# Attention on TensorE: transposing the last tile's probabilities ahead of the value products

## What was changed

In each step of a head the block that transposes the probabilities of tile `a - 1` moves from behind the half of the value products to ahead of it. Its waits move with it: for the exponential of tile `a - 1` and for the copy of tile `a - 2` (`pt_ready`). No instruction is added or removed, and the other engines' programs are the same.

```diff
--- before.py
+++ after.py
@@ -880,6 +880,16 @@
                             v_transposes(g, 1)
                         if a == 2:
                             v_transposes(g, 2)
+                        if 0 <= a - 1 < NT:
+                            t = a - 1
+                            q, u = divmod(t, 2)
+                            pe.wait_ge(s["exped"], NT * g + t + 1)
+                            if t:
+                                pe.wait_ge(s["pt_ready"], NT * g + t)
+                            for k in range(NT):
+                                last = pe.transpose(ps_t3[0:TR, k, 0:TR], S[0:TR, t % 2, k * TR:(k + 1) * TR],
+                                                    ident[0:TR, 0:TR])
+                            last.then_inc(s["probs_t"], 1)
                         if 0 <= a - 3 < NT:
                             q, half = divmod(a - 3, 2)
                             if a == 3:
@@ -893,16 +903,6 @@
                                           k == 0, k == NT - 1)
                             if half:
                                 last.then_inc(s["pv"], 1)
-                        if 0 <= a - 1 < NT:
-                            t = a - 1
-                            q, u = divmod(t, 2)
-                            pe.wait_ge(s["exped"], NT * g + t + 1)
-                            if t:
-                                pe.wait_ge(s["pt_ready"], NT * g + t)
-                            for k in range(NT):
-                                last = pe.transpose(ps_t3[0:TR, k, 0:TR], S[0:TR, t % 2, k * TR:(k + 1) * TR],
-                                                    ident[0:TR, 0:TR])
-                            last.then_inc(s["probs_t"], 1)
                         if a == 1:
                             pe.wait_ge(s["v_ready"], 3 * g + 2)
                             project(ps_vT[2], 2, 2).then_inc(s["vproj"], 1)
```

## What the kernel has to compute

```python
def _sparse_attention(x, src, dst, wq, bq, wk, bk, wv, bv, wo, bo):
    N, D = x.shape
    H, Dh = (NUM_HEADS, D // NUM_HEADS)
    q = (x @ wq + bq).reshape(N, H, Dh) * Dh ** (-0.5)
    k = (x @ wk + bk).reshape(N, H, Dh)
    v = (x @ wv + bv).reshape(N, H, Dh)
    scores = jnp.einsum('ehd,ehd->eh', q[src], k[dst])
    smax = jax.ops.segment_max(scores, src, num_segments=N)
    ex = jnp.exp(scores - smax[src])
    denom = jax.ops.segment_sum(ex, src, num_segments=N)
    attn = ex / denom[src]
    out = jax.ops.segment_sum(attn[:, :, None] * v[dst], src, num_segments=N)
    return out.reshape(N, D) @ wo + bo
```

## The kernel as it stood

| | |
|---|---|
| time, median of 3 runs | 2675.08 us (2672.85 to 2681.23) |
| profiled execution: its own time | 2676.25 us |
| profiled execution: its span | 2674.4 us |
| mean granted TensorE clock | 0.958 |
| TensorE matmul busy | 2365.0 us, 88% |
| VectorE busy | 1232.4 us, 46% |
| ScalarE busy | 697.9 us, 26% |
| probability transposes, L903 | x1600, 200.4 us |
| exponentials, L658 | x160, 214.2 us, 1339 ns each |
| copies of transposed probabilities, L670 | x160, 194.6 us, 1216 ns each |

### Profiler output for the unedited kernel

How to read it: one execution, slowest core, us unless ns; L and a number is a source line. 1 busy time by engine, 2 the same in 40 slices (tenths; PEclk the granted TensorE clock), 3 DMA queues, 4 the chain that set the end, 5 groups by cost and what they waited for, 6 DMA issues and landing times. The chain is left out here.

```text
span 2674.4 us, 37861 instructions
## 1 busy us (share of the span) xinstructions
PE 2365.0 (88%) x12852; PEld 1821.1 (68%) x12853; DVE 1232.4 (46%) x2585; ACT 697.9 (26%) x1015; POOL 466.9 (17%) x504
## 2 busy tenths in 40 slices
PE   1778599999989999998999998999999588899898
PEld 0677388886568888557888765888865455555564
DVE  7888644334543333555333455433345343443342
ACT  0111244442124444113444411444421000000000
POOL 5556550000000000000000000000000344443441
PEclk9988699999999999999999998999999799999999
DMA  1211010012000003000000300000051333433331
GB/s 23 85 28 29 3 15 12 12 45 67 20 25 12 4 12 99 19 22 21 12 12 0 108 16 25 13 12 12 30 176 42 116 106 102 114 105 87 98 116 43
DMA packets 84557, 126.72 MB, mean 47 GB/s; under 512 B 20233, under 2 KB 45867, under 8 KB 84249
## 3 DMA queue, kind: packets, MB, share of 16 engines
q1 hardware_dynamic: 63033, 71.78, 9.1%
q0 software_dynamic: 21376, 53.14, 7.5%
HBM read 109.10 MB, written 18.08 MB: 48 GB/s over the span
## 5 line engine op out<-in xcount | busy, mean ns | idle before, releaser
L741 PE MATMUL ps<-hbuf 128*125 128x125 bf16 (+2 forms) x5200 | 738.3, 299 | 129.7 <-DMA hbuf<-x_dram,idx 51.2
L741 PEld LDWEIGHTS ps<-hbuf 128*125 128x125 bf16 (+2 forms) x5200 | 653.8, 183 | 247.6 <-issue 101.3
L1264 DVE CUSTOM_DVE_ANT_0 hbuf<-ps,arena 125x1250 f32<-125x1250 f32 x160 | 233.4, 1459 | 335.2 <-PE ps L741 335.2
L658 ACT ACTIVATE hbuf<-hbuf,small 125x1250 f32<-125x1250 f32 x160 | 214.2, 1339 | 340.7 <-DVE small L1269 340.7
L549 POOL MEMSET arena<- 128x4608 f32 x1 | 3.9, 3940 | 1652.2 <-PE ps L741 1652.2
L741 PE MATMUL ps<-y_hi,w_hi 128*128 128x500 f32 (+1 forms) x576 | 213.5, 371 | 12.9 <-DVE y_lo L1193 10.7
L564 POOL DMA_INDIRECT hbuf<-x_dram,idx x200 | 191.3, 956 | 173.6 <-PE ps L741 117.5
L670 ACT ACTIVATE hbuf<-ps 125x1250 f32<-125x1250 f32 x160 | 194.6, 1216 | 45.3 <-PE ps L903 44.4
L741 PE MATMUL ps<-y_hi,w_lo 128*128 128x500 f32 (+1 forms) x576 | 205.6, 357 | 0.0
L741 PE MATMUL ps<-y_lo,w_hi 128*128 128x500 f32 (+1 forms) x576 | 205.6, 357 | 0.0
L903 PEld LDWEIGHTS ps<-ident,hbuf 125*125 125x125 f32 x1600 | 196.9, 188 | 6.7
(11 more groups left out here) (183 smaller groups left out, 2872.4 us busy)
## 6 DMA issues: line engine op xcount, KB each, us to landing
xs<-x_dram SPq DMA_DIRECT2D x4, 2500.0 KB
x_dram<-xs SPq DMA_DIRECT2D x40, 250.0 KB
w<-in_L_gnn_m_w SPq DMA_DIRECT2D x8, 1024.0 KB
arena<-in_L_gnn_bases SPq DMA_DIRECT2D x8, 1024.0 KB, 13.6
hbuf<-in_L_gnn_wq SPq DMA_DIRECT2D x16, 256.0 KB
hbuf<-in_L_gnn_wk SPq DMA_DIRECT2D x16, 256.0 KB
hbuf<-in_L_gnn_wv SPq DMA_DIRECT2D x16, 256.0 KB
w<-in_L_gnn_wo SPq DMA_DIRECT2D x4, 1024.0 KB
```

The lines of the kernel that those rows point to most:

```text
L658: act.activation(S[0:TR, t % 2], S[0:TR, t % 2], ACT.Exp, bias=nmx[:, t:t + 1], scale=SCALE, accum_out=den[:, t:t + 1]).then_inc(s["exped" ...
L741: return pe.matmul(o_, l_, r_, start=start, stop=stop)
L1264: dve.tensor_tensor_reduce(out=S[0:TR, t % 2], in0=ps_s[0:TR, 0:N], in1=Lb[:, t, :], scale=1.0, scalar=-3.0e38, op0=ALU.add, op1=ALU.max, ...
```

## On the chip

The kernel now needs 0.58% more time.

| | before | after |
|---|---|---|
| time, median | 2676.88 us of 6 runs (2672.85 to 2681.23) | 2692.12 us of 6 runs (2684.35 to 2699.42) |
| profiled execution: span | 2674.4 us | 2691.7 us |
| mean granted TensorE clock | 0.958 | 0.956 |

The ratio is 1.0058, 95% interval 1.0039 to 1.0076: slower, by 15.2 us between the medians.

The account below looks back on a forecast made before the run. TensorE was taken to set the pace in the attention stage. The forecast was 2675.1 us plus 12 x 1.45 = 17.4 us for step 10, nothing for the last heads: 2692.5 us, range 2686 to 2698.

Parts of the forecast that it names:

- full steps: Steps 4 to 9: the copy ends at 596.11, before the value products start at 596.54, so these steps stay as they are.
- step 3 keeps its wait of 0.60 us: Step 3 of a head: transposes and value products wait for the same copy anyway, so the stall of 0.60 us stays.
- in step 10 TensorE stands for 1.45 us: Step 10, without score products: transposes placed first start at 541.98 instead of 540.53, after the copy of tile 8.
- the sum: Step 10: copy of tile 8 ends at 541.84, plus 0.14, gives 541.98; minus 540.53 gives 1.45 us.
- the stall is the whole loss: 12 of the 16 heads have a next-head projection, which follows 1.45 us later: 12 x 1.45 = 17.4 us.
- nothing gives it back: Behind step 10: all that comes next hangs on TensorE, so the 1.45 us per head stays lost.
- the last head of a block counts nothing: Same hole and a later product, some 0.7 us more or less, before a DMA wait, 4 times, 11.4 us in total.
- ScalarE's copies, asked for earlier: Steps 3 to 9: each some 0.15 us shorter, 112 steps, about 17 us back, 2675 us; chance of within 0.3% 0.07.
- the clock might give a part back: Value products run under a clock or queue that returns part of the gap, no size given; chance of within 0.3% 0.07.

## Review

### Why the prediction was right

The cause of the outcome: in step 10 of a head, which has no score products, the transposes moved ahead of the value products reach their wait for ScalarE's copy of tile 8 before that copy has ended, because it still reads the PSUM banks that they write; TensorE idles 1.16 us there and the next head's projection starts 1.4 us later, 12 times. The 12 heads are 16.6 us longer, and the kernel went from 2676.9 to 2692.1 us. With the old order put back in that step alone, and the new one kept in all others, the kernel took 2676.8 us against 2676.7 us before; with the new order in that step alone it took 2698.5 us.

Point by point:

- That full steps stay as they are, because the copy ends before the transposes can start: right. The stretch from step 3 to step 9 is 31.13 to 31.15 us before and 31.09 to 31.13 us after.
- That step 3 keeps its wait of 0.60 us, only for another instruction: right; the wait for the copy is 0.60 us before the transposes now, and was 0.60 us before the value products.
- That in step 10 TensorE stands for 1.45 us until the copy of tile 8 is done: right in kind, a little high in size. It stands for 1.32 us. The time from the end of the copy to the transposes was taken from step 3 as 0.14 us and is 0.14 us (546.19 to 546.33). But the sum took the start of the copy from before, 0.20 us after the reciprocals' transpose; in the new order it starts 0.09 us after it, since it no longer has to wait for the transposes of tile 8, and it takes 1.20 instead of 1.22 us. With the change in step 10 alone, where the copy starts at 0.20 us as before, the stall is the 1.45 us of the sum.
- That the stall is the whole loss: not quite. The first product of the projection takes 0.09 us more behind value products than behind transposes, a term that the sum did not have. With it the loss of a head is 1.39 us, 16.6 us for 12 heads where 17.4 us were forecast; the two misses have opposite signs.
- That nothing gives it back: right for the 12 heads; each is longer by the whole loss.
- That the last head of a block counts nothing, since TensorE waits for a DMA behind it: right. The hole is there (4.71 instead of 3.31 us from step 10 to step 11), the last value products of the block start 626.27 - 620.80 = 5.47 us after the reciprocals' transpose of step 10 instead of 619.68 - 614.90 = 4.78 us, so 0.7 us later, as forecast, and the wait for the DMA of `b1c` shrinks from 11.4 to 8.1 us in total. From step 10 to the first product behind that wait the four blocks take 48.5 us before and 47.8 us after. With the new order in those four heads alone the sum is 48.3 us and the time of the kernel 2677.6 us, ratio 1.0011 (1.0002 to 1.0021): 0.5 to 5.6 us by the interval, for which these places show no source.
- That ScalarE's copies, asked for earlier, might shorten the steps (one way in which it could have ended level): they are asked for earlier, and ScalarE's idle time ahead of its copies falls from 44.4 to 24.1 us, but TensorE has no gap in those steps for that to fill. With the new order in steps 1 to 9 alone the ratio is 1.0005 (0.9992 to 1.0017).
- That the clock might give a part back (the other way): it had nothing to give. The granted clock is 1.00 in step 10 of all 12 heads after the change, as it was before.

That the forecast of 2692.5 us lies 0.4 us from the median of 2692.1 is in part luck. It started from 2675.1 us, where the median of six runs before is 2676.9, and added 17.4 us, where the medians differ by 15.2 (interval 10.4 to 20.3); the two differences nearly cancel. What bears the forecast out is the 16.6 us in the 12 heads.

What the transposes wait for was settled by two more runs. With one more copy of 1.20 us ahead of the copy of tile 8 the wait grew from 1.16 to 2.26 us. With the transposes of step 10 put into other PSUM banks, so that they need not wait for the copy, the new order kept and the same work done, the kernel took 2675.4 us against 2673.4 us before, ratio 1.0013 (0.9996 to 1.003). It is the banks, still held by the copy, that cost 1.17 of the 1.40 us, and not the exponential, which ends 1.1 us sooner; waiting for it costs 0.13 us of the rest.

The Trainium skill, Perfetto Trace Analysis, section Optimization Strategy, says that a gap which repeats on the engine that should be saturated can mean that there is no SBUF or PSUM left for the next tile. This trace agrees: the gap of 1.16 us comes back in each of the 16 heads, and other banks take it away where they were tried. The same page of the Trainium skill, section Optimizing Tensor Performance, advises letting independent groups of matmuls rotate through PSUM banks, so that one group's evacuation overlaps the next group's matmuls; with rotation in step 10 alone 1.17 of the 1.40 us came back.

### What to carry to other kernels

An order that costs nothing in the full steps of a pipeline can cost in its last steps, where the work that covered a copy has run out: look there, step by step, and ask of each instruction that moves forward whether its slowest wait is over by then. What hides the emptying of a single buffer is the work that stands between the group that filled it and the group that fills it next; if the order must change, a second buffer hides it as well. A hole costs its length times its count where TensorE sets the pace behind it; in the four heads with a DMA wait behind them, no delay was left at the first product after that wait. And a hole is best priced against what the old order already waits for: in those four heads 0.7 of the 1.4 us only took the place of an older wait.

### What the runs showed of the hardware

A hole in TensorE's work can cost more than its length. With one more copy by ScalarE ahead of the copy of tile 8, TensorE was idle for 2.26 us in step 10, and in each of the 12 heads the granted clock then fell from 1.00 to 0.50. In six of them it was still 1.00 for all or most of the transposes behind the hole and fell for the value products, which took 3.40 to 3.62 us instead of 1.93; in the other six it fell just before the transposes and was back at 1.00 within the value products. Transposes and value products together took 4.6 to 4.8 us either way, against 3.1 us in the changed kernel, and the kernel took 2721 us where 2706 us were expected. With a hole of 1.16 us, and with one of 1.29 us (the new order in step 10 alone), the granted clock stayed at 1.00 in the value products of all 12 heads. The Trainium skill, TensorE: Matmul & The Clock Gate, Part 1, tells of the two states, 2.4 GHz when busy and 1.2 GHz after idleness; the rows agree with the two levels.
